# Causal mask of attention probabilities: added in PSUM by TensorE ahead of the exponential, or selected by GpSimd behind it

### What is the reference?

```python
def _L0_attn_ref(hidden_states, wq, wk, wv, wo):
    ...                                   # q, k, v (32 heads of 16), rotary positions
    scores = jnp.einsum('bhqd,bhkd->bhqk', q, k) / jnp.sqrt(jnp.asarray(hd, q.dtype))
    causal = jnp.tril(jnp.ones((sl, sl), dtype=bool))
    scores = jnp.where(causal[None, None], scores, jnp.finfo(scores.dtype).min)
    attn = jax.nn.softmax(scores, axis=-1)
    out = jnp.einsum('bhqk,bhkd->bhqd', attn, v)
    out = out.transpose(0, 2, 1, 3).reshape(bs, sl, hs)
    return out @ wo

x = x + _L0_attn_ref(_layernorm(x, axis=-1), wq, wk, wv, wo)
x = x + _L0_ffn_ref(_layernorm(x, axis=-1), W_org, lora_down, lora_up, lora_keys, Wq)
```

### What does the change do?

The selects of GpSimd are taken out, with their semaphore and TensorE's wait on it. A second constant of 128 x 128, `causal_t` (0 where the query is at or after the key, -3e38 elsewhere), is built by GpSimd at the start. In a masked step, each pair of score matmuls is followed by two matmuls of 128 x 128 with the identity as weights, one for each head, which add `causal_t` to the first 128 columns of the scores in PSUM; the exponential then makes zeros there. That is 4 matmuls in each of the 64 masked steps, 256 in all.

```diff
--- before.py
+++ after.py
@@ -424,6 +424,7 @@
             "ident_b": sb("ident_b", [P, P], BF16),
 
             "causal": sb("causal", [P, P], BF16),
+            "causal_t": sb("causal_t", [P, P], BF16),
             "s_const": sem("constants_ready"),
             "s_weights": sem("weights_loaded"),
             "s_residual": sem("residual_loaded"),
@@ -601,13 +602,16 @@
             pool.memset(c["ident"][:, :], 0.0).then_inc(s_setup, 1)
             pool.memset(c["ident_b"][:, :], 0.0).then_inc(s_setup, 1)
             pool.memset(c["causal"][:, :], 0.0).then_inc(s_setup, 1)
-            pool.wait_ge(s_setup, 3)
+            pool.memset(c["causal_t"][:, :], 0.0).then_inc(s_setup, 1)
+            pool.wait_ge(s_setup, 4)
             for m in (c["ident"], c["ident_b"]):
                 pool.affine_select(out=m[:, :], in_=m[:, :], compare_op=ALU.not_equal, fill=1.0, base=0,
                                    pattern=[[-1, P]], channel_multiplier=1).then_inc(c["s_const"], 1)
 
             pool.affine_select(out=c["causal"][:, :], in_=c["causal"][:, :], compare_op=ALU.is_ge, fill=-3e38,
                                base=0, pattern=[[-1, P]], channel_multiplier=1).then_inc(c["s_const"], 1)
+            pool.affine_select(out=c["causal_t"][:, :], in_=c["causal_t"][:, :], compare_op=ALU.is_ge, fill=-3e38,
+                               base=0, pattern=[[1, P]], channel_multiplier=-1).then_inc(c["s_const"], 1)
 
             def rotate(i):
                 for u in range(NU):
@@ -791,7 +795,7 @@
 
         @block.tensor
         def _(pe):
-            pe.wait_ge(c["s_const"], 3)
+            pe.wait_ge(c["s_const"], 4)
 
             def transpose(i, t):
                 pe.wait_ge(s_xn, z.TT * i + t + 1)
@@ -914,7 +918,6 @@
 
         s_qk = stacks.s_qk
         s_exp = sem("exp_done")
-        s_mask = sem("masked")
         s_pv = sem("pv_done")
         s_hi = sem("w_hi_ready")
         s_lo = sem("w_lo_ready")
@@ -964,13 +967,6 @@
 
         @block.gpsimd
         def _(pool):
-            def mask(g, step):
-
-                pool.wait_ge(s_exp, 2 * (NS * g + step) + 2)
-                t = probs[step % RING][:, :, 0:P]
-                pool.affine_select(out=t, in_=t, compare_op=ALU.is_ge, fill=0.0, base=0,
-                                   pattern=[[0, z.GH], [1, P]], channel_multiplier=-1).then_inc(s_mask, 1)
-
             def split_rest(name, k):
                 pool.wait_ge(s_hi, pieces.index((name, k)) + 1)
                 pool.tensor_tensor(c[name + "_lo"][:, k], c[name][:, k], c[name + "_hi"][:, k].bitcast(F32),
@@ -979,8 +975,6 @@
             for g in range(z.G):
                 pair = (g - 3) // 2
                 for step in range(NS):
-                    if step in MASKED:
-                        mask(g, step)
                     if step == 3 and g + 1 < z.G:
 
                         wait(pool, s_pv, NS * g)
@@ -1057,18 +1051,22 @@
                     pe.wait_ge(row_max.s_rows[qc], DMA * (g + 1))
 
                 wait(pe, s_exp, 2 * n + pair - 1)
+                masked = step in MASKED
                 for h in (2 * pair, 2 * pair + 1):
                     mm = pe.matmul(st[pair][:, h % 2, 0:z.CT - q0(step)],
                                    ks[g % 2][0:z.ROWS + MP, kb // z.TT, h, kb % z.TT * P:(kb % z.TT + 1) * P],
-                                   qs[g % 2][0:z.ROWS + MP, qc, h, q0(step):], start=True, stop=True)
+                                   qs[g % 2][0:z.ROWS + MP, qc, h, q0(step):],
+                                   start=True, stop=not masked, skip_group_check=True)
+                if masked:
+                    for h in range(2):
+                        mm = pe.matmul(st[pair][:, h, 0:P], c["ident_b"][:, :], c["causal_t"][:, :],
+                                       start=False, stop=True, skip_group_check=True)
                 mm.then_inc(s_qk, 1)
 
             def weigh(g, step):
                 n = NS * g + step
                 qc, kb = STEPS[step]
                 pe.wait_ge(s_exp, 2 * n + 2)
-                if step in MASKED:
-                    pe.wait_ge(s_mask, len(MASKED) * g + MASKED.index(step) + 1)
                 if kb == 0:
 
                     wait(pe, finish.s_raw, z.NC * g + qc)
```

### What does the profiler show before the change?

The page is one execution under the profiler, slowest core; times in us unless marked ns, Lnnn a source line. Parts: engine busy times, 40 slices in busy tenths (PEclk is TensorE's granted clock), DMA queues, the critical chain, the costliest instruction groups (busy, mean ns, idle before and its releaser), DMA issues. The chain is left out here.

```text
span 480.0 us, 6295 instructions; the slowest of 8 cores (472.5 to 480.0 us)
## 1 busy us (share of the span) xinstructions
PE 381.4 (79%) x2290; PEld 198.7 (41%) x2290; DVE 289.4 (60%) x541; ACT 211.4 (44%) x338; POOL 133.1 (28%) x141
## 2 busy tenths in 40 slices
PE   1969884550889978896898699599599699989986
PEld 1758772430544323333333234134134133337775
DVE  4399524150586956586587387387388486247852
ACT  1443320220015744566465276375276275741651
POOL 1966844075002022024213132403322104030000
PEclk9989987875797997899799799799799799999959
DMA  8801234224220185134124123123113202350001
GB/s 232 292 24 32 93 93 104 93 88 104 85 79 1 34 207 170 34 67 122 35 65 109 52 61 108 54 55 101 65 56 79 87 13 68 59 165 0 1 1 44
DMA packets 21490, 38.78 MB, mean 81 GB/s; under 512 B 4564, under 2 KB 11220, under 8 KB 21460
## 3 DMA queue, kind: packets, MB, share of 16 engines
q1 hardware_dynamic: 20916, 38.25, 28.1%
q10 hardware_dynamic: 544, 0.13, 0.1%
HBM read 27.64 MB, written 10.60 MB: 80 GB/s over the span
## 5 line engine op out<-in xcount | busy, mean ns | idle before, releaser
L1005 ACT ACTIVATE probs<-bank_pair 128x1024 f32<-128x1024 f32 (+1 forms) x192 | 148.7, 812 | 122.0 <-PE bank_pair L1061 121.5
L1061 PE MATMUL bank_pair<-q_stack,k_stack 98*128 98x512 bf16 (+3 forms) x384 | 101.1, 350 | 37.6 <-DMA k_stack<-k_parts 33.6
L226 DVE TENSOR_REDUCE row_max<-bank 128x1 f32<-128x512 f32 (+3 forms) x155 | 93.9, 639 | 36.2 <-PE bank L201 33.9
L194 PE MATMUL bank<-k_stack,q_stack 96*128 96x512 bf16 (+3 forms) x337 | 98.6, 356 | 0.0
L226 DVE TENSOR_REDUCE row_max_early_keys<-bank 128x1 f32<-128x512 f32 x112 | 71.0, 682 | 44.9 <-PE bank L194 44.9
L971 POOL TENSOR_SCALAR_AFFINE_SELECT probs<-probs 128x512 f32<-128x512 f32 x64 | 43.1, 674 | 196.1 <-ACT probs L1005 196.1
L1078 PE MATMUL bank<-probs,v_group 128*32 128x512 f32 (+3 forms) x768 | 84.5, 514 | 2.6 <-ACT out_raw L932 2.6
L1061 PEld LDWEIGHTS bank_pair<-q_stack,k_stack 98*128 98x128 bf16 x384 | 31.1, 102 | 91.9 <-DMA k_stack<-k_parts 41.6
L194 PEld LDWEIGHTS bank<-k_stack,q_stack 96*128 96x128 bf16 x337 | 33.6, 105 | 49.8 <-DVE row_max_early_keys L226 13.0
L201 PE MATMUL bank<-causal,ident_b 128*128 128x128 bf16 (+2 forms) x155 | 40.0, 258 | 0.0
L1078 PEld LDWEIGHTS bank<-probs,v_group 128*32 128x32 f32 x768 | 15.8, 110 | 34.2 <-issue 17.0
(11 more groups left out here) (192 smaller groups left out, 527.5 us busy)
## 6 DMA issues: line engine op xcount, KB each, us to landing
out_by_group<-out_raw SPq DMA_DIRECT2D x7, 512.0 KB, 9.1
w_in<-in_w_in SPq DMA_DIRECT2D x12, 256.0 KB, 7.8
q_parts<-parts SPq DMA_DIRECT2D x24, 128.0 KB
q_stack<-q_parts SPq DMA_DIRECT2D x16, 192.0 KB
k_stack<-k_parts SPq DMA_DIRECT2D x16, 192.0 KB
q_stack<-in_x SPq DMA_DIRECT2D x8, 256.0 KB, 7.5
q_stack<-q_parts SPq DMA_DIRECT2D x16, 128.0 KB
k_stack<-k_parts SPq DMA_DIRECT2D x16, 128.0 KB
```

Source lines behind the costliest of these rows:

```text
L194: mm = pe.matmul(bank[:, j * width:(j + 1) * width], s.stacks.q[par][0:z.ROWS, qc, h0 + j, qt * P:(qt + 1) * P], s.stacks.k[par][0:z.ROWS, ...
L226: dve.reduce_max(to, bank[:, 0:heads * width].rearrange("p (h k) -> p h k", h=heads), AX.X).then_inc(s.s_taken, 1)
L1005: act.activation(probs[step % RING][:, 2 * pair:2 * pair + 2, 0:w], st[pair][:, :, 0:w], ACT.Exp, scale=z.HD ** -0.5).then_inc(s_exp, 1)
L1061: mm = pe.matmul(st[pair][:, h % 2, 0:z.CT - q0(step)], ks[g % 2][0:z.ROWS + MP, kb // z.TT, h, kb % z.TT * P:(kb % z.TT + 1) * P], qs[g % ...
```

### How fast was the old version?

| what | value |
|---|---|
| device time, median of 3 runs (lowest to highest) | 483.75 us (482.87 to 502.32) |
| profiled execution: its own time, and span of the slowest core | 481.75 us, 480.0 us |
| TensorE busy | 381.4 us, 79% of the span |
| VectorE busy | 289.4 us, 60% |
| ScalarE busy | 211.4 us, 44% |
| GpSimd busy | 133.1 us, 28% |
| GpSimd's selects on `probs` (L971) | 64 instructions, 43.1 us |
| exponentials (L1005) | 192 instructions, 148.7 us |
| granted TensorE clock, mean of the slowest core | 0.893 |

### What happened to the run time?

New time over old: 1.0084, so slower.

The changed kernel takes 487.07 us (median of 7 runs, 485.55 to 489.65), where the kernel before takes 483.75 us in the same session. The ratio is 1.0084, with a 95% interval of 1.0051 to 1.0117: 4.1 us slower (0.0084 x 483.75), clear of noise and within 2%. The spans of the eight cores, on average, are 476.4 us before and 480.6 us after, so the two traces differ by the same 4.2 us.

The account below looks back on a forecast made before the run. TensorE was taken to bound the attention phase between its waits for the stacks. Added matmuls cost +6 to +12 us, less 0.8 us for the selects and 3 us from the clock: 488.5 us, between 482 and 495 us.

Parts of the forecast that it names:

- The selects are off the path, but for the last one, which costs 0.8 us: Attention phase: removing 64 selects gives almost nothing, except about 0.8 us at the very end of the last group.
- The price of an added matmul, 0.06 to 0.10 us with its weight load: TensorE, masked steps: 0.06 to 0.10 us per added matmul, 1.0 to 1.6 us for the 16 of four masked steps.
- Steps 0 to 3 are swallowed by the wait for the stacks: Groups 1 to 6: the added length comes off the 3.5 to 5.9 us wait for the second chunk's stacks.
- Group 0 pays 1.0 to 1.6 us in its first four steps: Group 0: only the first four steps pay, since a wait of 2.96 us follows its last four.
- Steps 8 to 11 have nearly no slack and pay 1.0 to 1.6 us in each of groups 1 to 6: TensorE, groups 1 to 6: nearly no wait absorbs these steps' added matmuls, costing 6 x 1.0 to 1.6 us.
- Group 7 pays in part: Last group: pays part of the added matmuls' cost, as it has less for TensorE to do; no separate size given.
- The clock gives back 3 us: Behind shortened stack waits: some groups may keep full clock, worth about 2 us each time; 3 us counted in all.

### Why was the prediction right in size, and where its steps failed?

The prediction was 488.5 us with a range of 482 to 495 us; the kernel took 487.07 us. The forecast, slightly slower because TensorE gets more work than the removal of selects saves, held. Its sum did not hold term by term: the cost of steps 8 to 11 and the gain from the clock were both set too high, in opposite directions, and cancelled. That the time came within 1.5 us of the forecast is luck.

Some words for what follows. A group of heads has 12 steps. Ahead of step 4 TensorE waits for two loads: the second chunk's stacks, issued by SyncE about when the group begins, and the row maxima, a small load that ScalarE issues behind step 2. A loop is the stretch from step 4 of one group to step 4 of the next; five of them stand between groups 1 and 6.

**The main cause.** The change is 4.1 us slower because the added matmuls, 0.057 us each, lengthen TensorE's way, and this way is what the kernel waits for in two places. In the last two of eight groups no stack load is left to wait for, and the matmuls cost 2.2 us there: 0.9 us from step 4 of group 6 on, 1.25 us in group 7, by the traces. In the five loops before them they cost 0.5 us each, 2.5 us in all, out of 1.8 us of added matmuls a loop: the wait ahead of step 4, which the stack load had ended in 39 of 40 loops, is now ended by the row maxima in 33 of 40, and their load starts 0.68 us later behind the group's first scores. Against this stands 0.55 us saved at the very end. With the matmuls put into steps 9 to 11 of the first six groups alone the kernel ran at 1.0016 of the kernel before (0.9993 to 1.004), and with the selects merely taken out at 0.998 (0.9959 to 1.0). That the loops pay once the matmuls of steps 0 to 2 are added too is read from the landings of the two loads; these steps were tried by a run only with the stack load moved ahead.

**"The selects are off the path, but for the last one, which costs 0.8 us": about right in size, wrong in mechanism.** The kernel without any mask was 1.0 us faster, with an interval of 0 to 2.0 us. But nothing waits for the last select. It ends about 1.75 us behind the first scores of the last step, and the last two weighings start 2.70 us behind these at the earliest, with selects and without, because TensorE does matmuls of the output projection first. What varies is a wait of TensorE for VectorE, whose pieces of the attention output these matmuls need: 0.86 us on average before, 0.39 us with the selects taken out and nothing in their place, 0.10 us after the change. From VectorE's first instruction on these pieces (L350) to its last (L399) it was 4.97 to 5.41 us before, with selects running beside it, and 4.64 or 4.65 us in both kernels that have none.

**The price of an added matmul, 0.06 to 0.10 us with its weight load: a little high.** Twelve of them, from step 9 of group 6 to group 7, lengthened TensorE's time from 6.16 to 6.84 us, 0.057 us each, so the weight load is hidden. The Trainium skill, "TensorE: Matmul & The Clock Gate", section "Wait — 56ns, not 53.3ns?", gives 55.6 ns from start to start for 128 columns at 2.4 GHz; the trace's 0.11 us for a pair agrees.

**"Steps 0 to 3 are swallowed by the wait for the stacks": only in part.** In the changed kernel the first three steps of a group took 7.69 us in most groups instead of 7.28, and step 4 came 13.65 us behind the first scores instead of 13.97, so TensorE's idle time did become shorter. But the prediction knew only the stack load. Steps 0 to 2 also stand ahead of the issue of the row maxima, and these landed 0.16 us ahead of step 4, where the stack load had landed 0.69 us ahead. With the stack load moved ahead, so that the row maxima ended the wait in every loop, such matmuls in steps 0 to 3 added 0.28 us a loop.

**"Group 0 pays 1.0 to 1.6 us in its first four steps": too high.** From its first scores to its step 4 it took 10.61 us instead of 10.20, and step 4 of group 1 came at 192.5 us in both kernels, so nothing of it was left there.

**"Steps 8 to 11 have nearly no slack and pay 1.0 to 1.6 us in each of groups 1 to 6": this step failed.** It looked for slack in TensorE's waits, and found none between steps 8 and 11, which is so. But the end of step 11 released nothing that was waited for. The stack load of the next group stood in SyncE's queue behind the read of the softmax reciprocals, and that read waited for a round trip to DRAM of 5.00 us that begins with VectorE's reciprocal, 0.81 us behind the first scores of step 9. The load therefore went out 0.49 us after the next group's first scores on average, and TensorE could take 0.56 us longer in steps 9 to 11 with the loop still at 36.76 us (36.74 before). That the queue held the load back is shown by the kernel before with only these two DMAs exchanged: 0.9862 of the time (0.981 to 0.9914), 6.7 us faster. The Trainium skill, "DMA: Bandwidth & Descriptors", section "Anatomy of one DMA — SWDGE (gpsimd) path", says that any semaphore wait happens on the issuing sequencer before dispatch; the trace agrees for SyncE's queue too, with the load 0.61 us behind the read that waited.

**What the loop still pays.** On the way that ends with the row maxima a loop's 28 matmuls ahead of their issue, 1.6 us by price, show as 0.29 us from step 4 to step 9, 0.55 us from there to the next first scores and 0.68 us up to the issue. The row maxima had landed 0.72 us ahead of step 4 before and 0.16 us after, so 0.56 us of this was slack, and another 0.45 us came back because their load took 7.39 us to land instead of 7.84. Why it did is open. What is left is the 0.5 us. The first part holds some clock too: in group 1 step 4 to step 9 grew by 0.82 us, since there the clock fell behind the wait in all cores, where before it stayed up longer in half of them.

**Group 7 pays in part: right.** The 28 matmuls of the last group up to the scores of step 11 would be 1.6 us at 0.057 us each and cost 1.25 us: nothing in step 0, 0.11 us in step 1, 0.22 to 0.24 us in each of the other five masked steps.

**The clock gives back 3 us: failed.** The estimate was that waits shorter by 1 to 1.6 us would in some groups leave the full clock, worth 2 us each time. The waits did get shorter, from 4.5 to 5.9 us to 3.57 to 4.42 us in groups 2 to 6 of core 3, but the clock fell behind them all the same. Two first pairs of scores behind such waits, of core 3 after the change:

```profile
266.32 1.01 PE L1056 MATMUL bank_pair<-q_stack,k_stack 98*128 98x512 bf16 x2 [4.42 <-DMA k_stack<-k_parts]
...
303.13 1.01 PE L1056 MATMUL bank_pair<-q_stack,k_stack 98*128 98x512 bf16 x2 [3.57 <-DMA k_stack<-k_parts]
```

At full clock this pair takes 0.60 us. Granted clock in the stages of core 3 after the change, from the last step before a wait (the columns are busy time of each engine, granted clock, DMA share and GB/s):

```profile
372.00:377.60 5.60, 1.97 (x24) 0.88 (x20) 1.64 (x4) 0.77 (x2) 0.00 (x0) 1.00 0.29 115
377.60:380.00 2.40, 2.32 (x6) 0.87 (x7) 0.84 (x2) 1.02 (x1) 0.00 (x0) 0.50 0.13 17
380.00:382.00 2.00, 2.00 (x11) 0.35 (x9) 1.58 (x3) 1.02 (x1) 0.00 (x0) 0.50 0.19 66
382.00:384.00 2.00, 2.00 (x11) 0.71 (x7) 0.85 (x2) 0.00 (x0) 0.00 (x0) 0.50 0.19 61
384.00:386.00 2.00, 2.00 (x16) 0.80 (x16) 1.05 (x3) 1.82 (x2) 0.00 (x0) 0.90 0.00 0
```

The clock is still full through the wait and at half, the 1.2 GHz level, from the first scores of step 4 (377.68 us) on, until about 384.4 us. Over all eight cores the first pair took 0.61 us or less in 4 of 48 cases before and in none after. A clock that stays up is worth 1.1 us and not 2: in those four cases step 4 to step 9 took 15.4 us, in the others 16.6 us on average. The give-back of 3 us was not there, and what had been set too high for steps 8 to 11 made up for it.

### What carries over to other kernels?

An engine's stretch without waits is not yet on the path: ask what its end releases, and read in the issuing queue what else that DMA stands behind. Then ask which of several loads ends the wait, and by how much the next one is behind it. Here two instructions in SyncE's queue hid 12 matmuls a group, and exchanging them was worth 6.7 us to the kernel before, more than the change under study moved; with the added matmuls in place the same exchange was worth nothing (1.0104 of the kernel before, against 1.0084 without it), because another load had become the last. Work added to the busiest engine is paid first of all in the stages that have no load left to wait for, the last groups of the kernel above all.

### What did the runs show of the hardware that was not expected?

GpSimd's selects made some of VectorE's instructions longer. Near the end of the last group a cast of 64 x 1024 (L354) took 1.00 to 1.13 us on five cores and a subtraction of the same size (L358) 1.53 to 1.69 us on five, where they took 0.69 and 1.22 us on the other cores and on all cores of the two kernels without selects; both read and write SBUF. VectorE's row maxima of 128 x 512, which read PSUM, took 0.67 to 0.69 us whether GpSimd was at work or not.

How long a load takes depends on where it stands. The same stack load landed 13.43 us behind its issue when it stood behind the read of the reciprocals, 13.34 us with the added matmuls, and 10.45 us when it was issued ahead of that read. What makes the difference was not separated.

The length of a wait did not by itself foretell the clock behind it. With the stack load issued ahead of the reciprocals' read in both kernels, the time from step 3 to step 4 in groups 4 to 6 was about the same (5.5 to 5.7 us without the added matmuls, 5.6 to 5.8 us with them), yet from step 4 to step 9 TensorE took 16.0 us without and 17.0 us with them, of which the matmuls themselves are 0.23 us.
